# A two-hop graph layer on eight cores: the x and h0 rows summed by VectorE, adjacency halves and x groups stored contiguously, and the later value products of the first block made by GpSimd

## The diff under test

Three things change. The adjacency is handed over as 256 contiguous halves [128, 2048] instead of 128 chunks [128, 4096], and x as eight contiguous groups [128, 8, 256] instead of one array [128, 64, 256]; what a load brings stays the same. GpSimd makes the value products of tile groups 4 to 8, into the same buffers, and ScalarE waits for GpSimd's semaphore there. VectorE computes x + k0 * h0 in two operations over half of the rows each, ahead of the first and of the fourth unpacking, so that GpSimd adds one array per group instead of doing three operations; seven of the eight groups are added ahead of the last block's features, the eighth behind its combining.

```diff
+POOL_VALUES = 4
-    adj = nc.dram_tensor("adj", [NCH1, P, CH], F32, kind="ExternalInput").ap()
-    x = nc.dram_tensor("x", [P, T, F], F32, kind="ExternalInput").ap()
+    adj = nc.dram_tensor("adj", [2 * NCH1, P, CH // 2], F32, kind="ExternalInput").ap()
+    x = nc.dram_tensor("x", [NXG, P, XG, F], F32, kind="ExternalInput").ap()
...
-            return [xh[:, r // 4, i, r % 4 * UT:(r % 4 + 1) * UT, :] for i in range(2)]
+            return xh[:, r // 4, 0, r % 4 * UT:(r % 4 + 1) * UT, :]
...
-                sp.dma_start(x_tiles(g, 0, XG), x[:, g * XG:(g + 1) * XG, :]).then_inc(x_in[g], 16)
+                sp.dma_start(x_tiles(g, 0, XG), x[g]).then_inc(x_in[g], 16)
...
-                sp.dma_start(half_of(i), adj[i // 2, :, i % 2 * (CH // 2):(i % 2 + 1) * (CH // 2)])\
+                sp.dma_start(half_of(i), adj[i])\
                     .then_inc(adj_in[kind, slot], 16)
...
                 for s in range(2):
-                    act.wait_ge(S["v_done"], 2 * n + s + 1)
+                    if n < POOL_VALUES:
+                        act.wait_ge(S["v_done"], 2 * n + s + 1)
+                    else:
+                        act.wait_ge(S["p_v_done"], 2 * (n - POOL_VALUES) + s + 1)
                     act.activation(w1[:, t0:te, s, 0:FO], sums[:, n % 2, 0:te - t0, s, 0:FO], ACT.Copy, scale=1.0 / LO)\
                         .then_inc(S["hi_done"], 1)
...
-                if c < CPB - 2 * CPX and c % CPX == 1:
+                if c < CPB - 2 * CPX and c % CPX == 1 and c // CPX + 3 < POOL_VALUES:
                     value(c // CPX + 3)
...
+            def sum_xh(i):
+                dve.wait_ge(xh_in[i], 32)
+                dve.scalar_tensor_tensor(xh[:, i, 0, :, :], xh[:, i, 1, :, :], k0, xh[:, i, 0, :, :], ALU.mult, ALU.add)\
+                    .then_inc(S["xh_sum"], 1)
+
             placed = 0
+            sum_xh(0)
             for k in range(len(BATCHES)):
+                if k == 3:
+                    sum_xh(1)
...
+            pool.wait_ge(S["q_done"], 4)
+            for n in range(POOL_VALUES, len(VALUE_TILES)):
+                t0, te = VALUE_TILES[n]
+                pool.wait_ge(S["lo_done"], 2 * (n - 1))
+                for s, qs in enumerate((q1, q1p)):
+                    pool.tensor_tensor(sums[:, n % 2, 0:te - t0, s, 0:FO], h_own[:, t0:te, :],
+                                       spread(qs[:, t0:te], te - t0), ALU.mult).then_inc(S["p_v_done"], 1)
             pool.wait_ge(S["coef_chain"], 9)
             pool.wait_ge(S["edge_done"], 14)
...
-                row, tb = feat_own[:, r * UT:(r + 1) * UT, :], t2[:, 0:UT, :]
-                pool.wait_ge(xh_in[r // 4], 32)
-                add(pool.tensor_scalar(tb, xh_of(r)[1], k0, None, ALU.mult))
-                add(pool.tensor_tensor(row, row, tb, ALU.add))
-                add(pool.tensor_tensor(row, row, xh_of(r)[0], ALU.add))
+                row = feat_own[:, r * UT:(r + 1) * UT, :]
+                pool.wait_ge(S["xh_sum"], r // 4 + 1)
+                add(pool.tensor_tensor(row, row, xh_of(r), ALU.add))
...
                 if b == NB - 1:
-                    for r in range(GROUPS // 2):
+                    for r in range(GROUPS - 1):
                         add_rows(r)
                 features(b)
                 combine(pool, b - OB, "comb_chain")
+            add_rows(GROUPS - 1)
             for r in range(GROUPS):
-                if r >= GROUPS // 2:
-                    add_rows(r)
                 add_mean(r)
```

More of the change, by code:

```diff
@@ L317, in build_program @@
         names = """const_done tr_done ht_done vdots_done f_sb a_in temp_in stats_done aggr_done ve_done seed_done rstd_chain nb_done relu_done own_done sum_done
-            dots_done f_first f1_ps f1_sb f1_out a_row_in gm_chain gm_ps sig_e coef_chain z_done exp_done q_done q2_done v_done hi_done cols_done
+            dots_done f_first f1_ps f1_sb f1_out a_row_in gm_chain gm_ps sig_e coef_chain z_done exp_done q_done q2_done v_done hi_done cols_done p_v_done
             lo_done h_red h_sum edge_done cmp_done act_cmp_done mask_done pack_chain pack_done mm_done half_done  sums_out
             post_chain post_done w2_done f_sum f_mean_done unpack_done step_done
-            taken_done added_done comb_chain v_comb_chain add_chain rows_done comb_done v_comb_done final_done v_final_done""".split()
+            taken_done added_done comb_chain v_comb_chain add_chain rows_done xh_sum comb_done v_comb_done final_done v_final_done""".split()
         S = {n: sem(n) for n in names}
@@ L491, in _ @@
             half_x = XG // 2
-            sp.dma_start(x_tiles(0, 0, half_x), x[:, 0:half_x, :]).then_inc(x_first, 16)
-            sp.dma_start(x_tiles(0, half_x, half_x), x[:, half_x:XG, :]).then_inc(x_in[0], 16)
+            sp.dma_start(x_tiles(0, 0, half_x), x[0, :, 0:half_x, :]).then_inc(x_first, 16)
+            sp.dma_start(x_tiles(0, half_x, half_x), x[0, :, half_x:XG, :]).then_inc(x_in[0], 16)
             load_x(1)
@@ L1270 @@
         own = np.stack([own[i][chunk_order(i)] for i in range(GROUPS)])
-        adjs.append(np.concatenate([other.reshape(-1, P, CH), own.reshape(-1, P, CH)]))
+        chunks = np.concatenate([other.reshape(-1, P, CH), own.reshape(-1, P, CH)])
+        adjs.append(np.ascontiguousarray(chunks.reshape(-1, P, 2, CH // 2).transpose(0, 2, 1, 3)).reshape(-1, P, CH // 2))
     in_maps = []
@@ L1277 @@
         in_maps.append({
-            "adj": adjs[half], "x": tiles(x_core), "x_own": tiles(x_core[OWN:, :FO]),
+            "adj": adjs[half], "x": np.ascontiguousarray(tiles(x_core).reshape(P, NXG, XG, F).transpose(1, 0, 2, 3)), "x_own": tiles(x_core[OWN:, :FO]),
             "h0_own": tiles(h0[r[OWN:]][:, k[:FO]]), "a": np.ascontiguousarray(a[:, k].reshape(2, F // P, P).transpose(2, 1, 0)),
```

## The program it belongs to

```python
h = jnp.maximum(_layernorm(x, axis=-1), 0.0)
e = leaky_relu(h @ a[:F] + (h @ a[F:]).T, 0.2)       # N x N scores
U = softmax(where(adj > 0, e, -9e15), axis=1)
prop_u = U @ h                                       # first hop
rowsum = jnp.sum(U * 0.5 * U, axis=1)
coe = jax.nn.sigmoid(temp)
xi = h * rowsum[:, None]
feat = coe[2] * (prop_u - xi) + (1.0 - coe[2]) * (h + prop_u - xi)
feat = sign(feat) * where(abs(feat) > 1e-6, abs(feat) - 1e-6, 0.0)
pu = U @ feat                                        # second hop
feat_odd2 = feat - coe[3] * pu
feat_even2 = pu + feat_odd2 * rowsum[:, None]
feat_odd2 = coe[0] * feat_odd2 + (1.0 - coe[0]) * h0
return x + coe[1] * feat_even2 + (1.0 - coe[1]) * feat_odd2
```

## Baseline

| | before |
|---|---|
| time, median of 3 runs | 1009.98 us |
| profiled execution: its own time | 1009.21 us |
| profiled execution: span of the slowest core | 1007.7 us |
| spans of all cores | 1001.6 to 1007.7 us |
| busy: PE, DVE, ACT, POOL | 810.0, 837.2, 767.7, 514.5 us |
| DMA | 288.57 MB, mean 286 GB/s, main queue 85.8% of 16 engines' span |
| chain that ended last | PE 30%, DMA 25%, ACT 16%, DVE 16%, issue 10% |

### Its profile

One profiled execution on the slowest core, in us unless ns is written; L12 is line 12 of the kernel. 1 busy time (PEld: TensorE's weight loads), 2 busy tenths in 40 slices (PEclk: granted clock), 3 DMA queues, 4 the chain that ended last, 5 costly groups with the idle time before them and its releaser, 6 DMA issues.

```text
span 1007.7 us, 31204 instructions; the slowest of 8 cores (1001.6 to 1007.7 us)
## 1 busy us (share of the span) xinstructions
PE 810.0 (80%) x12525; PEld 795.1 (79%) x12525; DVE 837.2 (83%) x1300; ACT 767.7 (76%) x741; POOL 514.5 (51%) x634
## 2 busy tenths in 40 slices
PE   2974776758775776576859898999989999999996
PEld 1873766757765666576859898998989999999996
DVE  5999999888679867986798888979797979796768
ACT  3785998877787778777978989799898979791011
POOL 2450000692079006910584858577684848488774
PEclk9999999979888989799889999899999999999998
DMA  8997399999999999999999999999999999991000
GB/s 248 314 322 255 121 325 340 323 328 340 340 322 345 326 340 312 348 341 325 319 331 316 309 312 302 342 297 334 314 321 297 340 309 341 325 309 72 3 13 33
DMA packets 43430, 288.57 MB, mean 286 GB/s; under 512 B 5078, under 2 KB 6166, under 8 KB 9622
## 3 DMA queue, kind: packets, MB, share of 16 engines
q1 hardware_dynamic: 43286, 286.58, 85.8%
HBM read 284.43 MB, written 2.13 MB: 284 GB/s over the span
## 4 chain that ended last, share of the span: by engine, by line
PE 30%; DMA 25%; ACT 16%; DVE 16%; issue 10%; DVEq 0%; POOL 0%; SPq 0%; ACTq 0%; POOLq 0%
DMA adjb<-adj 24%; ACT edge L570 10%; PE acc L1051 8%; PE acc L1049 8%; PE acc L1023 7%; PE acc L1025 7%; ACT cmp L562 4%; DVE m L812 3%; DVE cmp L793 3%; DVE m L806 2%; DMA w<-x 1%; PE acc L996 1%; DVE um L729 1%; ACT w L607 1%; DVE edge L431 1%
## 5 line engine op out<-in xcount | busy, mean ns | idle before, releaser
L1049 PE MATMUL acc<-w,m 128*128 128x132 f16 x3520 | 458.5, 228 | 148.4 <-DVE m L812 136.2
L570 ACT ACTIVATE edge<-adjb 128x2048 uint8<-128x2048 f32 x248 | 466.4, 1912 | 75.8 <-DMA adjb<-adj 68.6
L1049 PEld LDWEIGHTS acc<-w,m 128*128 128x128 fp8e4 x3520 | 362.9, 103 | 159.8 <-issue 159.7
L1051 PE MATMUL acc<-w,m 128*128 128x132 f16 x3520 | 458.8, 231 | 0.0
L1051 PEld LDWEIGHTS acc<-w,m 128*128 128x128 fp8e4 x3520 | 354.0, 101 | 0.0
L793 DVE TENSOR_SCALAR cmp<-f1row,nodes 128x512 uint8<-128x512 f32 (+1 forms) x472 | 323.9, 723 | 0.4 <-DVE small L825 0.2
L806 DVE SCALAR_TENSOR_TENSOR m<-cmp,edge 128x1024 uint32<-128x1024 uint32 x110 | 144.6, 1314 | 111.2 <-ACT edge L570 95.2
L562 ACT ACTIVATE cmp<-f1row,nodes 128x512 uint8<-128x512 f32 (+1 forms) x296 | 222.1, 815 | 11.9 <-DVE m L806 10.7
L1161 POOL TENSOR_TENSOR sums<-sums,low 128x528 f32<-128x528 f32 (+1 forms) x12 | 20.5, 1709 | 342.2 <-ACT low L631 342.2
L812 DVE SCALAR_TENSOR_TENSOR m<-edge,m 128x1024 uint32<-128x1024 uint32 x110 | 149.7, 1361 | 0.0
L1025 PE MATMUL acc<-w,m 128*128 128x128 f16 x1184 | 136.1, 219 | 0.0
(11 more groups left out here) (213 smaller groups left out, 1231.8 us busy)
## 6 DMA issues: line engine op xcount, KB each, us to landing
adjb<-adj SPq DMA_DIRECT2D x248, 1024.0 KB, 13.0
w<-x SPq DMA_DIRECT2D x7, 1024.0 KB, 20.2
w<-adj SPq DMA_DIRECT2D x4, 1024.0 KB, 20.2
feat_own<-adj SPq DMA_DIRECT2D x2, 1024.0 KB, 28.1
pk<-adj SPq DMA_DIRECT2D x2, 1024.0 KB, 28.8
f1row<-f_scratch SPq DMA_DIRECT2D x4, 512.0 KB, 11.3
f1row<-f_scratch SPq DMA_DIRECT2D x8, 256.0 KB, 9.8
w<-x SPq DMA_DIRECT2D x2, 512.0 KB, 4.7
```

What stands on the lines that cost most here:

```text
L570: act.activation(edge[:, c % 2, i % 2 * (CH // 2):(i % 2 + 1) * (CH // 2)], half_of(i), ACT.Relu, scale=CLASS_SCALE).then_inc(S["edge_done ...
L1049: pe.matmul(acc[:, i, 0:2 * W], masks1[mask_slot(c)][:, cs].bitcast(F8), w1[:, j, 0, :], start=first, stop=False, skip_group_check=True)
L1051: last = pe.matmul(acc[:, i, 2 * W:4 * W], masks2[mask_slot(c)][:, cs].bitcast(F8), w1[:, j, 1, :], start=False, stop=final, skip_group_ch ...
```

## A guess before measuring

Bounds in turn: ScalarE to about 121 us, the adjacency stream, TensorE in the last quarter; VectorE closes. Products 0, sums 0, tail minus 2.5, contiguous halves minus 1.5: minus 4 from 1009.98, so 1006.0 us, range 1000.0 to 1011.0.

## On the chip

Change in run time: +0.55%.

| | before | changed |
|---|---|---|
| time, median of 11 runs | 1008.36 us | 1014.15 us |
| lowest to highest | 1005.77 to 1011.24 us | 1010.84 to 1016.02 us |
| profiled execution: its own time | 1009.21 us | 1014.39 us |
| profiled execution: slowest core's span | 1007.7 us | 1012.8 us |

The change makes the kernel slower: the ratio is 1.0055, with a 95% interval of 1.0045 to 1.0066, about 5.5 us. The forecast was 4 us faster, and the time lies above the stated range.

The account below looks back on a forecast made before the run.

Parts of the forecast that it names:

- the products, counted as 0: Before the stream restarts: five groups free VectorE about 6.5 us, ScalarE loses no work, then the stream sets the pace: 0.
- strongest way to slower: First block: GpSimd's products and VectorE's masks slow each other, ScalarE waits for products, restart moves: about 1015.5 us; slower 0.07.
- The tail: Kernel end: GpSimd stops about 12 us sooner, only one or two finishing groups remain after TensorE's end: minus 2.5 us.
- the 2.6 us assumed: VectorE's two added sums over 2,048 elements, about 2.6 us each, fall into its idle 7.17 us before 933 us: 0.
- The contiguous layout: Adjacency stream: packets stay 8 KB; minus 1.5 us, half a per cent of the 290 us the stream bounds.

## Looking back

### Why the prediction was wrong

**The main cause.** With only the products of tile groups 4 to 8 moved to GpSimd the kernel became 6.0 us slower (ratio 1.0060, 1.0037 to 1.0083); with all of the change but these products it was level with before (1.0006, 0.9994 to 1.0019). The whole change measured 1.0055. GpSimd's products make VectorE's compares and masks beside them longer, from 0.75 to 1.53 us and from 1.22 to 2.06 us; ScalarE then stood idle for 1.77 and 1.32 us, waiting for masks, in a stretch in which it had had no gap and in which the adjacency queue stood still until ScalarE had emptied a slot. The stream restarted about 3.3 us late. That this loss comes from the products beside VectorE is shown; how the rest of the 6.0 us arises behind the restart is open.

**The step that failed: the products, counted as 0.** The forecast moved five pairs of products from VectorE to GpSimd and put that at nothing: ScalarE sets the restart of the adjacency stream and loses no work. But the windows before the restart showed two full engines: at 110 to 115 us ScalarE 5.00 of 5 and VectorE 5.00 of 5. ScalarE needs VectorE's masks before it may fill the next bytes, so an engine that had no slack was made slower. VectorE was in fact the slower of the two: two chunks took ScalarE 10.33 us (from 108.80 to 119.13 us) and VectorE 10.92 us (between the same masks, from 106.84 to 117.76 us), and from 130 us on ScalarE waited 0.48 us for a mask in the kernel before already. The forecast saw 6.5 us that VectorE would be freed of and did not ask what VectorE pays: for each two chunks VectorE was rid of 1.20 us of products (start to start), but the compare took 0.80 us more to the next start, the mask 0.84 us more, and the two compares behind it with a short wait 0.39 us more, 2.03 us in all: from one mask to the same mask two chunks on it took 11.76 us instead of 10.92 us. The same prediction read such a lengthening in the tail, 1.77 us for a group while GpSimd works against 0.87 us alone, and used it only as a gain there. As its strongest way to slower it named that products and masks slow each other and that ScalarE waits for the products, with 1015.5 us, and gave slower 0.07; measured was 1014.15 us. The first half of that came true; a wait of ScalarE for a product did not show.

**Contention, not dependence.** In the changed kernel ScalarE also depends on GpSimd's products, which could have cost by itself. When GpSimd made the products a second time into a buffer that nobody reads, and ScalarE went on waiting for VectorE's own, the kernel was 5.5 us slower (1.0054, 1.0040 to 1.0068), with the same 1.53 and 2.06 us.

**The place decides.** With the whole change, but GpSimd making only the last two groups, behind the restart, the same lengthened operations appear and ScalarE waits 2.11 us at 132 us, but the time is that of before (1.0003, 0.9992 to 1.0015) and of the same kernel with no products on GpSimd (1.0006). From the restart on the adjacency stream, at a DMA share of 1.00, sets the pace. So the part of the forecast that counted work behind the restart as free was right for these two groups.

**The tail: right.** The forecast gave 2.5 us for taking two of three operations per row group off GpSimd at the end. From TensorE's last matmul to the end the kernels took 9.5 us before and 6.8 us with the sums, 2.7 us less, and the sums alone made the kernel 2.1 us faster (0.9979, 0.9968 to 0.9990). The mechanism is borne out too: GpSimd stopped 15.5 us ahead of TensorE's last matmul instead of 2.7 to 2.8 us, and VectorE had one finishing group left to begin behind that matmul instead of two. VectorE's two sums of x and h0 took 1.28 and 1.27 us, not the 2.6 us assumed, since each covers 1,024 elements per partition, and they fell into its idle time as forecast.

**The contiguous layout: wrong.** Forecast was 1.5 us less, half a per cent of a stretch of 290 us; no row stood behind either figure. Alone the layout made the kernel 1.8 us slower (1.0018, 1.0006 to 1.0030). The stream's pace did not change: 324.5 us for 100 halves against 325.1 us before, 334 GB/s against 333. What the 1.8 us are is open: in the one profile the mean core ended as before and only the slowest was later, while over all runs the mean core was 1.1 us later (1004.8 against 1003.7 us). The three parts measured alone add up to 6.0 + 1.8 - 2.1 = 5.7 us, against 5.5 us measured together.

**Not settled.** The late restart accounts for 3.3 us. Of the adjacency's 256 halves, which the kernel takes in order, half 14 was 3.5 us late in the changed kernel and half 140 2.5 us; between halves 180 and 255, where TensorE is nearly full, it lost 3.7 us more. Part of it can be seen in the granted clock. Behind a pause of TensorE near 740 us, of 2.6 us in the kernel before and 2.8 us in the changed one, TensorE ran on at full clock in the first and fell to the lower level, 1.2 GHz instead of 2.4, for a while in the second. The rows give busy time and count of TensorE, its weight loads, VectorE, ScalarE and GpSimd, then the granted clock, the DMA share and GB/s; first before, then changed, both of core 4:

```profile
740.00:745.00 5.00, 5.00 (x87) 5.00 (x88) 4.69 (x6) 5.00 (x6) 4.19 (x5) 1.00 1.01 295
```

```profile
740.00:745.00 5.00, 4.55 (x51) 4.64 (x52) 4.69 (x7) 5.00 (x5) 4.19 (x5) 0.66 1.03 331
```

In these 5 us TensorE did 51 matmuls instead of 87, at a granted clock of 0.66, and in the next 5 us 91 instead of 81. Between 640 and 960 us all eight cores have such a stretch in the changed kernel and in the one with only the products moved, two of eight before, and two to six of eight in the others. Over all runs and cores the mean granted clock was 0.943 to 0.944 in the three kernels with products on GpSimd ahead of the restart, and 0.949 to 0.950 in all the others. Whether the lower clock follows from the late restart, or lengthens the kernel on its own, was not tested, and the stretches do not cover all of the 3.7 us.

### What to carry to other kernels

Do not take work moved to GpSimd for free unless VectorE has slack beside it, or neither the longer operations nor the engines that wait for them set the time; compare the same operation of VectorE with and without GpSimd beside it in the trace before the sum is made. Where two engines are both full ahead of an event that starts a stream, take nothing of either for spare: put such work behind the event. Price each part by itself: here a gain of 2.1 us was hidden in a loss of 5.5 us.

### What the runs showed of the hardware

A VectorE operation that meets a product of GpSimd looks held until the product is over, and the product until the VectorE operation is over. In the changed kernel five operations of the two engines follow each other near 120 us, each begun before the one ahead of it had ended. VectorE's first mask ended at 119.08 us, GpSimd's first product at 119.97, VectorE's compare at 120.52, the second product at 121.43 and VectorE's second mask at 122.51 us. The compare ended 0.55 us behind a product, though it had begun at 118.99 us and takes 0.75 us alone; the second mask ended 1.08 us behind one, though it had begun at 120.45 us and takes 1.22 us alone. The two products ended 0.89 and 0.91 us behind a VectorE operation. The longest product, 3.76 us, began at 99.22 us, while VectorE worked without a pause, and ended 0.9 us behind VectorE's own pair of products. At half speed for as long as both run, the second mask would have ended near 122.2 us (an estimate from the same rows).

The Trainium skill, SBUF — State Buffer, section "SBUF: two separate sides", says that VectorE and GpSimd share a pair of ports as "an exclusive lock, not a bandwidth split": the instruction that starts first, of GpSimd or of VectorE in a 2-port mode or with two SBUF inputs (these against a GpSimd operation that reads SBUF), has it for its whole length and the other is blocked. The trace agrees for the mask, which has two inputs, with the ends above, and for the products, which read SBUF. The compare has one tensor input and would have to run in a 2-port mode; that it was held agrees, but no run here shows its mode.

A layout of the loads in which each partition's 8 KB came from rows 16 KB apart (the adjacency) moved as fast as a contiguous one: 333 against 334 GB/s at a DMA share of 1.00, from 200 to 400 us.
